# First layer: normalising over channels with pixels on the partitions, and the blend over two steps

## What was changed

The inverse transform takes its constant as weights and the products as moving data, so that its result has pixels on the partitions: the two patches of 64 pixels in each 128 go to partitions 0 to 63 and 64 to 127 of one bank, 4 x 96 columns. ScalarE sums over the channels (a copy with an accumulated output), scales to minus the mean, squares and sums, and takes the root; VectorE makes reciprocal and shift; ScalarE writes the normalised tile; TensorE turns it back in four pieces, to channels on the partitions; ScalarE applies gamma and beta. The centring matmul, the mean matmul and the spreading of the reciprocal are gone. The output convolution moves behind the second half of q and k, VectorE's operations are put in another order, the blend's weighing is done in even steps and the rest of it in odd ones, and the gather's lead is 20 beats and no longer 16.

TensorE:

```diff
-                    if back2:
-
-                        pe.wait_ge(t3_ready, n - 1)
-                        pe.wait_ge(sd_ready, n - 1)
-                        pe.wait_ge(res_ready, n - 2)
-                        pe.matmul(p_y[0:WIDE, :], wo[:], t3[k % 2][:], start=True, stop=True).then_inc(y_ready, 1)
...
+                        pe.wait_ge(gain_ready, n - 1)
                         boxes.turn(pe, *turned(u, k), p_c)
                     if back:
 
                         pe.wait_ge(prod_ready, 2 * n)
-                        pe.wait_ge(rb_ready, n - 1)
-                        for t in range(4):
-                            for h in range(2):
-                                m = pe.matmul(p_o[0:C2, t * 128 + h * 64:t * 128 + h * 64 + 64], prod[(k - 1) % 2][:, h, t, :],
-                                              env.c("combine"), start=True, stop=True)
-                                if beat and t == h == 0:
-                                    boxes.beat(m)
+                        pe.wait_ge(nrm_ready, n - 1)
+                        for h in range(2):
+                            m = pe.matmul(p_o[64 * h:64 * h + 64, 0:4 * C2], env.c("combine"),
+                                          prod[(k - 1) % 2][:, h, :, :], start=True, stop=True)
+                            if beat and h == 0:
+                                boxes.beat(m)
                         m.then_inc(o_ready, 1)
                     if front:
                         conv_qk(k, n, 1)
+                    if back2:
+
+                        pe.wait_ge(t3_ready, n - 1)
+                        pe.wait_ge(res_ready, n - 2)
+                        pe.matmul(p_y[0:WIDE, :], wo[:], t3[k % 2][:], start=True, stop=True).then_inc(y_ready, 1)
                     if back:
-                        pe.wait_ge(o_copied, n)
-                        pe.wait_ge(t1_ready, n - 1)
-                        if boxes and turn_box:
-                            boxes.bank_free(pe, *turned(u, k))
-                        pe.matmul(p_c[0:C2, :], env.c("center"), conv[:], start=True, stop=True).then_inc(c_ready, 1)
...
                                   boxes.beat if beat else None, (1, 8)).then_inc(v_ready, 1)
-
-                        pe.wait_ge(sq_ready, n)
-                        pe.wait_ge(res_ready, n - 1)
-                        for t in range(4):
-                            m = pe.matmul(p_y[:, t:t + 1], sq[:, 128 * t:128 * t + 128], env.c("mean96"), start=True, stop=True)
-                        m.then_inc(var_ready, 1)
                     if front:
                         transforms(n, k)
                     if back:
 
-                        pe.wait_ge(rs_ready, n)
+                        pe.wait_ge(nrm_ready, n)
+                        pe.wait_ge(gain_ready, n - 1)
+                        if boxes and turn_box:
+                            boxes.bank_free(pe, *turned(u, k))
                         for t in range(4):
-                            m = pe.matmul(p_o[0:C2, 128 * t:128 * t + 128], rs[:, t:t + 1].broadcast_to([128, C2]), env.c("ident"), start=True, stop=True)
+                            m = pe.matmul(p_c[0:C2, 128 * t:128 * t + 128], nrm[:, t, :], env.c("ident"), start=True, stop=True)
                             if beat and t == 0:
                                 boxes.beat(m)
-                        m.then_inc(b_ready, 1)
+                        m.then_inc(turned_ready, 1)
```

ScalarE:

```diff
                                        p_qk[half][:, 0:4 * C2], ACT.Copy).then_inc(qk_copied, 1)
+                    if back2:
+                        act.wait_ge(turned_ready, n - 1)
+                        act.wait_ge(t3_ready, n - 2)
+                        act.activation(gain[:], p_c[0:C2, :], ACT.Identity, bias=beta[:], scale=gamma[:]).then_inc(gain_ready, 1)
                     if front:
                         copy_qk(0)
                     if back:
                         act.wait_ge(o_ready, n)
-                        act.wait_ge(c_ready, n - 1)
-                        act.activation(conv[:], p_o[0:C2, :], ACT.Copy).then_inc(o_copied, 1)
+                        act.wait_ge(nrm_ready, n - 1)
+                        for t in range(4):
+                            s = act.activation(junk[:, t, :], p_o[:, C2 * t:C2 * t + C2], ACT.Copy, accum_out=total[:, t:t + 1])
+                        s.then_inc(total_ready, 1)
+                        act.wait_ge(total_ready, n)
+                        act.wait_ge(shift_ready, n - 1)
+                        act.activation(mu[:], total[:], ACT.Copy, scale=-1.0 / C2).then_inc(mu_ready, 1)
+                        act.wait_ge(mu_ready, n)
+                        for t in range(4):
+                            s = act.activation(junk[:, t, :], p_o[:, C2 * t:C2 * t + C2], ACT.Square, bias=mu[:, t:t + 1],
+                                               accum_out=square[:, t:t + 1])
+                        s.then_inc(sq_ready, 1)
                     if front:
                         copy_qk(1)
+                    if back:
+                        act.wait_ge(sq_ready, n)
+                        act.wait_ge(rs_ready, n - 1)
+                        act.activation(sd[:], square[:], ACT.Sqrt, bias=env.eps[:, 0:1], scale=1.0 / C2).then_inc(sd_ready, 1)
+                    if front:
 
                         act.wait_ge(v_ready, n - 1)
...
                     if back:
-                        act.wait_ge(c_ready, n)
-                        act.wait_ge(var_ready, n - 1)
-                        act.activation(sq[:], p_c[0:C2, :], ACT.Square).then_inc(sq_ready, 1)
-                        act.wait_ge(var_ready, n)
-                        act.wait_ge(rs_ready, n - 1)
-                        act.activation(sd[:], p_y[:, 0:4], ACT.Sqrt, bias=env.eps[:, 0:1]).then_inc(sd_ready, 1)
+                        act.wait_ge(shift_ready, n)
+                        act.wait_ge(turned_ready, n - 1)
+                        for t in range(4):
+                            s = act.activation(nrm[:, t, :], p_o[:, C2 * t:C2 * t + C2], ACT.Identity,
+                                               bias=shift[:, t:t + 1], scale=rs[:, t:t + 1])
+                        s.then_inc(nrm_ready, 1)
                     if front:
                         for h in range(2):
                             act.wait_ge(f_ready, 2 * n + h + 1)
...
-                    if back:
-                        act.wait_ge(b_ready, n)
-                        act.wait_ge(t1_ready, n - 1)
-                        act.activation(rb[:], p_o[0:C2, :], ACT.Copy).then_inc(rb_ready, 1)
-                        act.wait_ge(t1_ready, n)
-                        act.wait_ge(t3_ready, n - 1)
-                        act.activation(t1[:], t1[:], ACT.Identity, bias=beta[:], scale=gamma[:]).then_inc(t2_ready, 1)
```

VectorE (the multiplication by v, the residual, the lower parts and the products only change places; their lines are left out):

```diff
-                    if boxes and front and k % 2:
-                        boxes.blend(dve, u, k // 4, k // 2 % 2)
+                    if boxes and front:
+                        for part in ((1, 2) if k % 2 else (0,)):
+                            boxes.part(dve, u, k // 4, k // 2 % 2, part)
+                    if boxes and turn_box:
+                        boxes.residual(dve, *turned(u, k), p_c)
...
                     if back:
                         dve.wait_ge(sd_ready, n)
-                        dve.wait_ge(b_ready, n - 1)
+                        dve.wait_ge(nrm_ready, n - 1)
                         dve.reciprocal(rs[:], sd[:]).then_inc(rs_ready, 1)
...
-                    if back:
-                        dve.wait_ge(rb_ready, n)
-                        dve.wait_ge(t2_ready, n - 1)
-                        dve.tensor_tensor(t1[:], p_c[0:C2, :], rb[:], ALU.mult).then_inc(t1_ready, 1)
-                        dve.wait_ge(t2_ready, n)
-                        dve.wait_ge(v_ready, n)
-
-                        dve.wait_ge(y_ready, n - 2)
-                        dve.tensor_tensor(t3[(k - 1) % 2][:], p_v[0:C2, :], t1[:], ALU.mult).then_inc(t3_ready, 1)
+                        dve.wait_ge(rs_ready, n)
+                        dve.tensor_tensor(shift[:], mu[:], rs[:], ALU.mult).then_inc(shift_ready, 1)
+                    if back2:
+                        dve.wait_ge(res_ready, n - 1)
+                        q = n - n_first - 2
+                        dve.bn_stats(env.stats[:, ds(q, 1), :].rearrange("p e k -> p (e k)"), rows).then_inc(stats_done, 1)
```

GpSimd:

```diff
-                    boxes.gather(pool, 0, U, 16)
+                    boxes.gather(pool, 0, U, 20)
```

More of the change, by code:

```diff
@@ L368, in layer0 @@
         prod = [sb(f"prod{i}", [NPROD, 2, 4, C2]) for i in range(2)]
-        conv, sq = sb("conv", [C2, QPX]), sb("sq", [C2, QPX])
-        sd, rs = sb("sd", [128, 4]), sb("rs", [128, 4])
-        rb, t1 = sb("rb", [C2, QPX]), sb("t1", [C2, QPX])
+        nrm, junk = sb("nrm", [128, 4, C2]), sb("junk", [128, 4, C2])
+        total, square = sb("total", [128, 4]), sb("square", [128, 4])
```

(51 more changed lines are left out.)

## The program it belongs to

```python
hidden = conv1x1(gn(x)); qkv = depthwise3x3(hidden); q, k, v = split(qkv, 3)   # 96 channels each
out = irfft2(rfft2(q 8x8 patches) * rfft2(k 8x8 patches))
mu, var = mean(out, channels), var(out, channels)
normed = (out - mu) / sqrt(var + 1e-5) * gamma + beta
x = x + conv1x1(v * normed)                                   # first layer
# third layer: (A + D - B - C) / area, each a bilinear sample of an integral image (gathered records)
```

## Where the time went without the edit

| what | value |
|---|---|
| profiled execution's own time | 25507.03 us |
| its span | 25505.5 us |
| TensorE busy | 23815.7 us (93%) |
| VectorE busy | 15811.9 us (62%) |
| ScalarE busy | 7039.7 us (28%) |
| GpSimd busy | 10957.5 us (43%) |
| granted TensorE clock, mean | 0.951 |

### Its profile

One profiled execution on the slowest core, in us unless ns is written; L12 is line 12 of the kernel. 1 busy time (PEld: TensorE's weight loads), 2 busy tenths in 40 slices (PEclk: granted clock), 3 DMA queues, 4 the chain that ended last, 5 costly groups with the idle time before them and its releaser, 6 DMA issues. The chain is left out here.

```text
span 25505.5 us, 440196 instructions
## 1 busy us (share of the span) xinstructions
PE 23815.7 (93%) x147480; PEld 16191.6 (63%) x147480; DVE 15811.9 (62%) x23975; ACT 7039.7 (28%) x13096; POOL 10957.5 (43%) x8564
## 2 busy tenths in 40 slices
PE   6998998989999999899999988999999889998999
PEld 5775555667765556577655565777555647676767
DVE  4445555556668874566688845665888556666643
ACT  2333332123333321233333301333333112222222
POOL 0000000046656640366566602665666118787820
PEclk9999998899999998999999979999999799999999
DMA  3220001444432224444322234443222246666643
GB/s 81 57 62 26 20 21 43 115 100 102 99 76 80 79 69 110 105 102 100 80 80 78 75 94 111 101 102 84 79 79 80 82 116 136 136 142 133 140 92 73
DMA packets 875645, 2256.60 MB, mean 88 GB/s; under 512 B 257480, under 2 KB 509132, under 8 KB 762800
## 3 DMA queue, kind: packets, MB, share of 16 engines
q1 hardware_dynamic: 454512, 1309.67, 22.8%
q0 software_dynamic: 419840, 928.94, 14.4%
HBM read 1860.59 MB, written 385.13 MB: 88 GB/s over the span
## 5 line engine op out<-in xcount | busy, mean ns | idle before, releaser
L1706 POOL DMA_INDIRECT e_got<-table,e_idx x6144 | 7892.7, 1285 | 4230.8 <-issue 1766.9
L1722 POOL DMA_INDIRECT e_got<-table,e_idx x2048 | 2776.9, 1356 | 706.8 <-issue 492.6
L1114 DVE SCALAR_TENSOR_TENSOR b_acc<-b_z,b_dwc,b_acc 112x1024 f32<-112x1024 f32 x2112 | 2617.4, 1276 | 4.2
L285 PE MATMUL d_p<-d_xs,d_ws 125*96 125x512 f32 x9216 | 2480.7, 414 | 80.8 <-issue 57.2
L516 PE MATMUL a_p_qk<-a_wst,a_stack 125*128 125x192 f32 x12288 | 2424.1, 333 | 26.1 <-DMA a_stack<-in_xp 8.4
L1043 ACT ACTIVATE b_ys<-b_p_in 128x304 f32<-128x304 f32 x2112 | 893.8, 423 | 5223.8 <-PE b_p_in L975 5223.7
L943 PE MATMUL b_p_conv<-b_z,b_diag_a 64*64 64x512 f32 x19008 | 2277.7, 599 | 1.5 <-DVE b_g_a L1129 1.5
L1760 DVE TENSOR_TENSOR e_got<-e_got,e_wt 128x1536 f32<-128x1536 f32 x1024 | 1772.5, 1747 | 693.2 <-DMA e_got<-table,e_idx 690.2
L1100 DVE TENSOR_TENSOR b_ym<-b_p_f,b_mask 128x304 f32<-128x304 f32 x2112 | 1001.3, 474 | 1796.3 <-PE b_p_f L918 1785.8
L516 PEld LDWEIGHTS a_p_qk<-a_wst,a_stack 125*128 125x128 f32 x12288 | 2012.1, 190 | 123.8 <-ACT a_qh L638 80.2
L925 PEld LDWEIGHTS b_p_z<-const,b_ym 128*66 128x66 f32 (+2 forms) x12672 | 1649.3, 171 | 429.4 <-issue 32.9
(11 more groups left out here) (274 smaller groups left out, 40024.3 us busy)
## 6 DMA issues: line engine op xcount, KB each, us to landing
e_got<-table,e_idx POOLq DMA_INDIRECT x8192
a_stack<-in_xp SPq DMA_DIRECT2D x256, 387.0 KB
c_stack<-planes SPq DMA_DIRECT2D x256, 387.0 KB
d_stack<-planes SPq DMA_DIRECT2D x256, 387.0 KB
table<-i_acc SPq DMA_DIRECT2D x256, 384.0 KB, 2.3
b_x<-planes SPq DMA_DIRECT2D x132, 395.1 KB
b_xr<-planes SPq DMA_DIRECT2D x264, 197.5 KB
planes<-b_out SPq DMA_DIRECT2D x264, 197.5 KB
```

Of the source, the lines that this page charges most:

```text
L285: mm = pe.matmul(out, ws[i][:, dx, lo:hi], xs[j][:, r0:r0 + QROWS, dx:dx + W], start=(dx == i == j == 0), stop=False)
L1114: dve.scalar_tensor_tensor(out=a, in0=rows, scalar=dwc[0:M[D], D, k:k + 1], in1=a, op0=ALU.mult, op1=ALU.add).then_inc(chain, 1)
L1706: pool.indirect_dma_start(out=self.got[q][:, t, c * REC:(c + 1) * REC], out_offset=None, in_=self.flat, in_offset=bass.IndirectOffsetOnAxi ...
L1722: pool.indirect_dma_start(out=self.got[q][:, t, c * REC:(c + 1) * REC], out_offset=None, in_=self.flat, in_offset=bass.IndirectOffsetOnAxi ...
```

## A guess before measuring

TensorE was taken to set the first layer's pace, losing 1014 to 1393 us of work over 512 steps; a middle saving of 1200 us, less 150 us of waiting, gave 24,470 us, range 24,150 to 24,850 us.

## Timing with the edit

Faster: a run takes 3.8% less time than it did.

The kernel takes 24548.57 us after the change (median of 4 runs, 24546.61 to 24568.73) against 25515.26 us before (25500.96 to 25534.23): a ratio of 0.9622, 95% interval 0.9606 to 0.9639. The profiled execution of after has a span of 24567.2 us at a mean granted clock of 0.945.

What follows compares the result with a forecast made beforehand.

Steps and rivals of the forecast that it cites:

- work taken off TensorE: First layer, 512 steps: TensorE sets the pace and loses 1.98 to 2.72 us a step, 1014 to 1393 us in all.
- The four turns: TensorE in each first-layer step: four turns replace four broadcast matmuls of the same size, counted as equal.
- The inverse transform: TensorE, each step: four instructions of 384 columns replace sixteen of 64, saving 0.74 us if column halves overlap, otherwise nothing.
- The strongest way to be slower: Between inverse transform and turn: half of ScalarE's 5.9 us stands open, costing 2.95 us a step; about 26,020 us; slower 0.04.
- the earlier weighing of the boxes: Weighing one step earlier, having waited 0.1 us before: the greater lead should mostly cover it; no separate cost given.
- 150 us of new waits: ScalarE's normalisation comes before the products' copies, so some waiting may remain: 0.3 us a step allowed, 150 us.
- The main term: TensorE, each step: removing the centring matmul saves 1.03 us and the mean over channels 0.95 us, 1.98 us together.

## Afterwards

### Why the prediction was nearly right, and which step failed

**The main cause: work taken off TensorE.** The prediction said that TensorE sets the pace of the first layer and that the time falls by what is taken off it. That holds: a step of the first layer without a box went from 15.07 to 12.60 us of TensorE's timeline, with TensorE 96% busy before and after in stretches of about 2000 us. Putting the centring and the mean matmuls back, as work that nothing waits for, made the changed kernel 721.5 us slower (25270.09 us against 24548.57 us, from 25515.26 us before the change) and each step 1.7 us longer. These two groups are the largest part of the gain. The four turns that replaced the spreading of the reciprocal took what it had taken, 1.08 us against 1.09 us.

**The size of that term.** It was put at 1.98 us a step, from the busy time of the two groups over the number of steps; put back, they cost 1.7 us. A group's busy time overlaps its neighbours': the centring was busy for 1.02 us from 5814.38 us in the trace before, but the next matmul began 0.45 us after it. Measured start to start in the timelines, output convolution and centring together went from 1.36 us to 0.46 us for the convolution alone, 0.90 us less, and the mean had taken 0.88 us: 1.78 us for the two.

**The inverse transform.** The prediction left open a saving of 0 to 0.74 us a step, by whether the two halves of the array's columns run side by side. They do: the four instructions take 0.80 us, and with the weights spread over the whole width of the array 1.29 us; that kernel took 24662.44 us, 113.9 us more than the change. Against the old form, sixteen instructions in 1.33 us, that saves 0.53 us a step. The Trainium skill says in "TensorEngine Tiling (Array Packing)", section Key Properties, that different tiles can load weights and multiply in parallel; the trace agrees with 0.80 us against 1.29 us, short of a halving. Of these 0.49 us the step shows 0.3 us, as the matmuls next to the form over the whole width are 0.19 us closer to it.

**What it did not name.** The output convolution stood behind the first half of q and k and waited 0.21 us there for VectorE; one place behind, it waits no more, and the first half of q and k is followed 0.28 us sooner (by the timelines; no run moved it alone). All in all the step is 2.47 us shorter, 512 of them 1265 us, where the prediction's middle was 1200 us.

**The chain through ScalarE.** The strongest way to be slower was that half of twelve short operations, bounded at 5.9 us, would stand open between inverse transform and turn. It did not come about: over 67 steps TensorE waited 0.6 us in all for the normalised tile. In the timeline of all engines after the change, the normalisation in the step from 5821.55 to 5834.15 us reads:

```profile
5829.98 1.40 ACT L639 ACTIVATE a_nrm<-a_p_o,a_shift,a_rs 128x96 f32<-128x96 f32 x4 [0.20 <-DVE a_shift L716]
```

It ended at 5831.38, 1.69 us ahead of the turn at 5833.07; sums and squares took 2.70 us before it (5825.29 to 5827.99), so the twelve are 4.1 us, and they are covered by TensorE's work on the second half of q and k, the convolution for v and the transforms.

**The step that failed: the earlier weighing of the boxes, which "the greater lead should mostly cover".** It did not. The weighing had waited 0.1 us for the gathered records in 1700 us of the kernel before, and moving it one step earlier was put at nothing. With the blend put back whole into the odd steps, and the lead back at 16 beats, the kernel took 24376.16 us, 172.4 us less than the change; with the blend whole and the lead of 20 beats kept it took 24373.12 us. So the split of the blend costs, and with the blend whole the lead changes nothing. Of those us the split cost 154 in the first layer of images 1 to 3 by the traces (5139.3 to 4985.1 us). In image 2 GpSimd, which issues the gathers, had stood idle 0.67 us ahead of each before the change; after it, 0.33 us, where 0.30 us lies between any two, so there was no room left that a greater lead could have used. A unit's sixteen gathers then need an estimated 26.5 us, from 1.354 us each and 0.30 us between them, and the two steps of a unit take 26.1 us where nothing waits; with the blend whole a gather takes 1.318 us, the sixteen 25.9 us. That the split costs is shown. Whether it costs by the pace of the gathers, as these numbers suggest, or by asking for the records earlier, no run took apart. A wait of nearly zero in the kernel before showed only that the records came in time at the old place and the old pace, not how much room there was.

**What was not foreseen: ScalarE's loop.** The program of its eight steps grew (ScalarE's instructions in the whole trace went from 13096 to 22312), and at the jump back ScalarE stood idle about 4 us, once or twice in each pass of eight steps, in images 0, 1 and 3; in the kernel before it never did. With that loop alone written out image 0 fell from 1644.8 to 1590.0 us. In images 1 to 3 nothing was won by it alone (5139.3 us before it, 5167.5 us with it), since there the gathered records were the next thing to be late; with the blend whole as well the kernel took 24292.25 us. The Trainium skill says in "Runtime: NRT & Kernel Launch", section Instruction fetch mechanics, that a taken branch whose target lies outside the two pages of instructions held has to wait for the target to be fetched. The trace agrees: the idle time goes when the jump goes, and the DMA queue of the kind "instruction" carried 76 to 79 packets in each of the images 0, 1 and 3, but 13 in image 2, where ScalarE stood so only once, for 3.5 us. Why the same loop needs no packets in image 2 was not tested.

**The sum.** Predicted: 1200 us saved, 150 us of new waits, 24,470 us. Measured: 1265 us by the steps, 256 us lost to the late records and the loop together (the kernel with both put right is faster by that), 24,548.57 us; what is left of the difference, some 40 us, lies outside these steps (start and end of the images, and the other layers) and was not followed up. The time lies 79 us above 24,470 us, within 24,150 to 24,850. Some of that closeness is luck. The main term was 0.20 us a step too large, which the inverse transform (0.53 us where the middle of the range was 0.37 us) and the move of the output convolution, 0.28 us that nobody had counted, more than made up; the waits were 106 us more than allowed. An allowance for waiting was right to make, but it was argued from ScalarE's place in the chain, where there was room, and the waiting came from the records and from the loop.

### What to carry to other kernels

Price work taken off the engine that sets the pace by the distance from start to start in its timeline, not by a group's busy time. When a step gets shorter, look at everything that had merely been in time, above all at data from transfers: moving its first use earlier needs proof of how long it lay there, which a wait of zero does not give, and idle time left on the engine that issues the transfers. And a loop body that grows on a side engine can cost time at its jump, though the engine is half idle.

### What the runs showed of the hardware

The wait of TensorE in a long step cost more than itself. In the step from 5804.22 to 5821.55 us of the changed kernel ScalarE's idle 4 us made TensorE wait 1.99 us (up to 5809.08). Busy time and granted clock in pieces of this step:

```profile
core 0: us, PE busy (x) PEld busy (x) DVE busy (x) ACT busy (x) POOL busy (x), PEclk, DMA share, GB/s
5799.73:5804.22 4.49, 4.49 (x25) 2.63 (x23) 2.50 (x6) 2.37 (x7) 3.31 (x4) 1.00 0.42 106
5804.22:5806.90 2.68, 2.68 (x17) 2.58 (x16) 0.62 (x2) 0.00 (x0) 2.03 (x3) 1.00 1.06 161
5806.90:5811.57 4.67, 2.68 (x14) 1.14 (x12) 2.35 (x2) 1.15 (x2) 3.76 (x4) 0.84 1.00 144
5811.57:5815.10 3.53, 3.53 (x18) 3.53 (x17) 3.04 (x3) 2.64 (x17) 2.92 (x3) 0.72 1.05 222
5815.10:5821.55 6.45, 6.45 (x32) 3.69 (x31) 3.24 (x7) 3.98 (x10) 4.87 (x4) 1.00 0.83 199
```

The granted clock was 1.00 up to the wait, 0.84 in the piece with it, 0.72 in the 3.5 us after and 1.00 from there on, so that part of these stretches ran at the lower level of 1.2 GHz. The inverse transform took 1.47 us to the next start (5810.10 to 5811.57) where it takes 0.80 us, and the whole step 17.33 us where an even step takes 13.5 us: 3.8 us for a wait of 2 us.

A sum that ScalarE takes along is an instruction of its own, 0.21 us long, eight in a step. They hardly lengthen the chain, four copies with their sums starting 0.23 us apart (5811.72, 5811.96, 5812.18, 5812.40), but they lengthen the program of the loop.

GpSimd's gathers took longer while VectorE ran the blend's operations. In image 2 of the kernel with the blend whole (10050 to 11600 us), the 287 gathers that met no operation of VectorE took 0.95 to 0.96 us each, and the 179 that met one of the blend's on the gathered records took 2.38 us on average and 4.55 us at most; the one at 11005.00 us took 4.44 us, across two weighings of 1.75 us each. In image 2 of the kernel before it was the same: 0.95 us against 2.06 us. This is part of why GpSimd had so little room once the steps were shorter.
